# Graph network with routed experts: the second edge list sorted first, with the first list's count and the layernorm laid beside the sorts

**Profile.** The page is one execution under the profiler, slowest core; times in us unless marked ns, Lnnn a source line. Parts: engine busy times, 40 slices in busy tenths (PEclk is TensorE's granted clock), DMA queues, the critical chain, the costliest instruction groups (busy, mean ns, idle before and its releaser), DMA issues. The chain is left out here.

```text
span 7539.7 us, 121420 instructions
## 1 busy us (share of the span) xinstructions
PE 5264.5 (70%) x33223; PEld 3817.7 (51%) x33224; DVE 4594.3 (61%) x11222; ACT 1419.1 (19%) x3237; POOL 4339.4 (58%) x5208
## 2 busy tenths in 40 slices
PE   1787888785255555655655545999999999899940
PEld 1786666664144444444444444555555555477730
DVE  3967777653755555555555455565555555677777
ACT  0002333332000000000000001222222222166630
POOL 0003888787377777777777712666555565456640
PEclk9999888765577777777777666999999999899965
DMA  1001222111533333333333686111111112711128
GB/s 45 0 0 50 64 60 64 60 59 50 173 104 104 104 104 104 104 104 104 104 104 104 91 152 135 38 37 37 37 37 31 37 37 37 31 41 41 41 95 328
DMA packets 356018, 574.78 MB, mean 76 GB/s; under 512 B 100018, under 2 KB 259248, under 8 KB 347162
## 3 DMA queue, kind: packets, MB, share of 16 engines
q0 software_dynamic: 153984, 270.69, 17.6%
q1 hardware_dynamic: 123828, 236.42, 9.5%
q10 hardware_dynamic: 77922, 64.19, 2.6%
HBM read 458.15 MB, written 112.87 MB: 76 GB/s over the span
## 5 line engine op out<-in xcount | busy, mean ns | idle before, releaser
L983 POOL DMA_INDIRECT ns_got<-xs_d,ns_index x1880 | 1803.2, 959 | 693.5 <-issue 551.5
L1006 PE MATMUL ns_part<-ns_got,ns_spread 128*128 128x256 f32 x3760 | 1370.3, 543 | 1167.7 <-DMA ns_got<-xs_d,ns_index 1012.6
L1006 PEld LDWEIGHTS ns_part<-ns_got,ns_spread 128*128 128x128 f32 x3760 | 1045.6, 285 | 1492.3 <-issue 1229.2
L1288 POOL DMA_INDIRECT am_got<-tab_d,am_index x1192 | 1138.3, 955 | 1013.4 <-ACT am_index L1303 680.3
L1028 DVE TENSOR_TENSOR agg<-agg,ns_part 128x256 f32 x1880 | 792.0, 421 | 1110.0 <-PE ns_part L1006 996.8
L1413 DVE TENSOR_REDUCE am_most<-am_spread 128x4 f32<-128x512 f32 x1192 | 805.1, 690 | 785.5 <-PE am_spread L1349 666.9
L1789 PE MATMUL ex_h_ps<-ex_ut,ex_w 128*128 128x256 f32 x2368 | 732.1, 436 | 0.0
L722 POOL DMA_INDIRECT rec_gnn<-g_grains,g_index x468 | 579.5, 1238 | 214.8 <-issue 142.0
L1809 PE MATMUL ex_y_ps<-ex_w,ex_hid 128*128 128x256 f32 x2368 | 675.7, 408 | 0.6 <-ACT ex_hid L1800 0.6
L1349 PE MATMUL am_spread<-am_side_t,am_head 36*128 36x512 bf16 x1192 | 478.6, 402 | 82.5 <-DVE am_most L1413 82.2
L1789 PEld LDWEIGHTS ex_h_ps<-ex_ut,ex_w 128*128 128x128 f32 x2368 | 437.1, 205 | 186.2 <-issue 144.9
(11 more groups left out here) (333 smaller groups left out, 8026.9 us busy)
## 6 DMA issues: line engine op xcount, KB each, us to landing
co_y<-y_d SPq DMA_DIRECT2D x14, 3584.0 KB, 13.9
g_keys<-bucket_gnn SPq DMA_DIRECT2D x52, 792.0 KB
y_d<-ex_y SPq DMA_DIRECT2D x49, 768.0 KB, 4.2
ns_got<-xs_d,ns_index POOLq DMA_INDIRECT x1880, 2.8
g_keys<-bucket_gat SPq DMA_DIRECT2D x32, 792.0 KB
am_got<-tab_d,am_index POOLq DMA_INDIRECT x1192
xs_d<-sl_out ACTq DMA_DIRECT2D x14, 896.0 KB, 6.1
x_d<-rt_x ACTq DMA_DIRECT2D x14, 896.0 KB, 6.3
```

The lines of the kernel that those rows point to most:

```text
L983: pool.indirect_dma_start(got[:, slot, g], None, xs_d, bass.IndirectOffsetOnAxis(ap=index[:, slot, g:g + 1], axis=0)).then_inc(gathered[sl ...
L1006: pe.matmul(part[:, g, 0:D], spread[:, slot % 2, g], got[:, slot, g], start=True, stop=True).then_inc(multiplied, 1)
L1288: pool.indirect_dma_start(got[:, slot, g, 0:TABW], None, tab_d, bass.IndirectOffsetOnAxis(ap=index[:, slot, g:g + 1], axis=0)).then_inc(ga ...
```

**Timings so far.**

| what | value |
|---|---|
| time, median of 3 runs | 7563.01 us (7561.09 to 7571.57) |
| profiled execution: its own time, its span | 7541.48 us, 7539.7 us |
| busy over the span: TensorE, VectorE, ScalarE, GpSimd | 5264.5, 4594.3, 1419.1, 4339.4 us |
| granted TensorE clock over the span | 0.818 of full speed |
| counts | about 150 to 605 us of the span |
| starts of both lists | about 605 to 650 us |
| both sorts | about 650 to 1868 us |
| turning of records and layernorm | about 1868 to 2008 us |

**Reference program.**

```python
def _layernorm(x, axis=-1, eps=1e-05):
    m = jnp.mean(x, axis=axis, keepdims=True)
    v = jnp.var(x, axis=axis, keepdims=True)
    return (x - m) / jnp.sqrt(v + eps)

def reference(x, src, dst, edge_weight, ..., L0_ffn_edge_index):      # x: 12500 x 256, 212500 edges
    def _L0_gnn_ref(x, row, col, values, out_norm, in_norm):
        msg = (out_norm * x)[col] * values[:, None]
        return in_norm * jax.ops.segment_sum(msg, row, num_segments=12500)
    def _forward(x, edge_index, ...):                                 # 131072 more edges
        h = x @ W_gat                                                 # 4 heads x 4 experts
        ...                                                           # softmax over each node's edges, sum of messages
        ...                                                           # top 2 of 4 experts, two-layer FFN of each, gated
    deg = jnp.maximum(jax.ops.segment_sum(jnp.ones(dst.shape), dst, num_segments=12500), 1.0)
    deg_isqrt = deg ** (-0.5)
    x = x + _L0_gnn_ref(_layernorm(x), src, dst, edge_weight, deg_isqrt[:, None], deg_isqrt[:, None])
    x = x + _L0_ffn_ref(_layernorm(x)[None], ..., L0_ffn_edge_index)[0]
    return x
```

**Patch.** The kernel calls in this order: `count_edges` of the second list alone; `sort_grains` with the second list first and the first list behind it; `turn_records`, which is what `scaled_layernorm` did to the records (now one list loaded by GpSimd's queue and the other by SyncE's); `neighbour_sum`. The first list's count and degrees are made by `EdgeTally` inside the second list's sort: 52 columns a block, in two halves of 26, in one buffer of their own. The layernorm is `SortedLayernorm`, inside the first list's sort: four tiles for every two blocks, in that same buffer, in place, with the scaling on ScalarE. The start positions of each list are worked out just ahead of its own sort and no longer both ahead of the first. The comparisons that make `match` and `one_lane` are cut into four instructions each.

```diff
@@ build @@
-                count_edges(nc, gnn, gat, tile_of_edge, planes["gnn"], tally, dis, C)
-                sort_grains(nc, (gnn, gat), planes, tally, bucket_d, rec_d, chunk_tile, C)
+                count_edges(nc, gat, tile_of_edge["gat"], tally["gat"], C)
+                sort_grains(nc, gat, gnn, tile_of_edge["gnn"], planes, tally, bucket_d, rec_d, chunk_tile, x, xs_d, dis, C)
...
-                scaled_layernorm(nc, x, xs_d, dis, (gnn, gat), rec_d, rec, C)
+                turn_records(nc, (gnn, gat), rec_d, rec, C)
@@ new: class EdgeTally @@
+    def code(self, dve, digit, block, h):
+        cols = bass.ds(block * self.cols + h * self.half, self.half)
...
+        wait(dve, self.counted, 2 * block + h)
+        for one, digits, source, n in ((self.one_bin, digit[:, 0:BINS], self.tile_of_edge[:, cols], BINS),
+                                       (self.one_hi, self.digit_hi[:], self.planes[:, 0, cols], NT),
+                                       (self.one_lo, digit[:], self.planes[:, 1, cols], P)):
+            dve.tensor_tensor(one, no(digits), of(source, n), ALU.is_equal).then_inc(self.coded, 1)
...
+    def count(self, pe, ps, block, h):
...
+        pe.wait_ge(self.coded, 6 * block + 3 * h + 3)
+        for c in range(self.half):
+            at = 128 + (1 - h) * self.half + c
+            pe.matmul(ps[0:BINS, at:at + 1], self.one_bin[:, c // 2, :, c % 2], self.C["ones_b"][:], start=True, stop=True)
+        for c in range(self.half):
+            last = pe.matmul(ps[:, 192 + h * NT:192 + (h + 1) * NT], self.one_lo[:, c // 2, :, c % 2],
+                             self.one_hi[:, c // 2, :, c % 2], start=(c == 0), stop=(c == self.half - 1))
+        last.then_inc(self.counted, 1)
+
+    def take(self, dve, ps, step):
+        halves = [h for h, block in ((1, step - 1), (0, step)) if self.inside(block)]
...
+        dve.wait_ge(self.counted, done)
...
+        dve.tensor_copy(self.tally[0:BINS, bass.ds(first, self.half * len(halves))], ps[0:BINS, n:n + self.half * len(halves)]
+                        ).then_inc(self.tallied, 1)
+        for k, h in enumerate(halves):
+            dve.wait_ge(self.tallied, 3 * step + k if 1 in halves else 1)
+            dve.tensor_tensor(self.degree[:], self.degree[:], ps[:, 192 + h * NT:192 + (h + 1) * NT], ALU.add
+                              ).then_inc(self.tallied, 1)
@@ new: class SortedLayernorm @@
+    def moments(self, dve, j, slot, turn):
...
+        for k in range(n):
+            dve.bn_stats(self.stats[:, k], self.x[:, slot, k]).then_inc(self.seen, 1)
...
+    def apply(self, act, j, slot):
+        act.wait_ge(self.scaling, 3 * j + 3)
+        for k in range(self.tiles(j)):
+            act.activation(self.x[:, slot, k], self.x[:, slot, k], ACT.Identity, bias=self.shift[:, k:k + 1],
+                           scale=self.scale[:, k:k + 1]).then_inc(self.normed, 1)
@@ sort_grains, TensorE @@
+                if s is gat:
+                    wait(pe, placed, 2 * (step - 1))
+                    edges.room_in(pe, step)
+                    edges.count(pe, place_ps[:, slot % 2], step - 1, 1)
                 if due(step):
-                    pe.wait_ge(matched, step + 1)
                     wait(pe, placed, 2 * (step - 1))
                     for g in range(GROUPS + 2):
+                        if g == GROUPS and s is gat:
+                            edges.count(pe, place_ps[:, slot % 2], step, 0)
                         if g < GROUPS:
+                            pe.wait_ge(matched, PIECES * step + g * PIECES // GROUPS + 1)
@@ sort_grains, VectorE @@
-                    ts(match[0:B, slot % 2], keys[0:B, slot % 2], pidx[0:B, 0:1], None, ALU.is_equal).then_inc(matched, 1)
+                    for c in range(0, BLOCK_EDGES, BLOCK_EDGES // PIECES):
+                        part = slice(c, c + BLOCK_EDGES // PIECES)
+                        ts(match[0:B, slot % 2, part], keys[0:B, slot % 2, part], pidx[0:B, 0:1], None, ALU.is_equal
+                           ).then_inc(matched, 1)
...
+                    if s is gat:
+                        edges.code(dve, digit, step, 0)
...
-                    tt(one_lane[:, k % 2], digit[:].unsqueeze(1).to_broadcast([P, HALF, P, 2]),
-                       lane[:].rearrange("p (a b) -> p a b", b=2).unsqueeze(2).to_broadcast([P, HALF, P, 2]),
-                       ALU.is_equal).then_inc(coded, 1)
+                    for c in range(0, HALF, HALF // PIECES):
+                        part = slice(c, c + HALF // PIECES)
+                        last = tt(one_lane[:, k % 2, part], digit[:].unsqueeze(1).to_broadcast([P, HALF // PIECES, P, 2]),
+                                  lane[:].rearrange("p (a b) -> p a b", b=2)[:, part].unsqueeze(2)
+                                  .to_broadcast([P, HALF // PIECES, P, 2]), ALU.is_equal)
+                    last.then_inc(coded, 1)
...
+                if s is gat:
+                    edges.take(dve, place_ps[:, k % 2], m)
+                if due(step) and s is gat:
+                    edges.code(dve, digit, step, 1)
+                if s is gnn:
+                    norm_steps(step - at.first_block, slot, i, dve=dve)
```

More of the change, by code:

```diff
@@ L351, in keep, with turn_records @@
             last.then_inc(self.kept, 1)
[L354 to L356 removed]
+def turn_records(nc, lists, rec_d, rec, C):
     with ExitStack() as ctx:
         records = [RecordTurn(nc, ctx, s, rec_d[s.name], rec[s.name]) for s in lists]
[L359 to L371, removed]
@@ L372, in scaled_layernorm, with _ @@
         block = ctx.enter_context(nc.Block())
+        @block.gpsimd
+        def _(pool):
+            records[0].load(pool)
         @block.sync
         def _(sp):
[L376 to L420, removed]
+            records[1].load(sp)
         @block.tensor
@@ L516, in _, with count_edges @@
                 pe.transpose(pt[:, b % 2, 0:P], hi[:, b * P:(b + 1) * P], C["ident"][:]).then_inc(turned, 1)
-def count_edges(nc, gnn, gat, tile_of_edge, planes, tally, dis, C):
-    lists = (gnn, gat)
-    steps = [s.cols // COUNTED for s in lists]
+def count_edges(nc, s, tile_of_edge, tally, C):
+    steps = s.cols // COUNTED
+    PAIRS = COUNTED // 2
     with ExitStack() as ctx:
@@ L603, in _, with __init__, prepare, inside @@
-            run_steps(pe, steps[1], gat_body)
-        @block.scalar
-        def _(act):
-            act.wait_ge(clipped, 1)
-            act.activation(root[:], deg[:], ACT.Sqrt).then_inc(rooted, 1)
+            run_steps(pe, steps, body)
+class EdgeTally:
+    def __init__(self, nc, ctx, s, blocks, tile_of_edge, planes, tally, dis, C):
+        sb = lambda n, sh, dt: ctx.enter_context(nc.sbuf_tensor(f"et_{n}", sh, dt))
+        sem = lambda n: ctx.enter_context(nc.semaphore(f"et_{n}"))
+        self.s, self.tile_of_edge, self.planes, self.tally, self.dis, self.C = s, tile_of_edge, planes, tally, dis, C
+        self.blocks, self.cols = blocks, s.cols // blocks
+        self.half = self.cols // 2
+        self.pairs = self.half // 2
+        assert self.cols * blocks == s.cols and self.pairs * 4 == self.cols and self.cols <= 64
+        sizes = [self.pairs * 2 * n for n in (BINS, NT, P)]
+        self.room = sb("room", [P, sum(sizes)], BF16)
+        place = [sum(sizes[:k]) for k in range(4)]
+        self.one_bin, self.one_hi, self.one_lo = (
+            self.room[:, place[k]:place[k + 1]].rearrange("p (a n b) -> p a n b", a=self.pairs, b=2) for k in range(3))
+        self.digit_hi = sb("digit_hi", [P, NT, 2], BF16)
+        self.degree = sb("degree", [P, NT], F32)
+        self.root = sb("root", [P, NT], F32)
+        self.coded, self.counted, self.tallied, self.clipped, self.rooted, self.made = (
+            sem(n) for n in ("coded", "counted", "tallied", "clipped", "rooted", "made"))
+    def prepare(self, dve, digit):
+        dve.tensor_scalar(self.digit_hi[:], digit[:, 0:NT], float(P), None, ALU.mult).then_inc(self.made, 1)
+        dve.memset(self.degree[:], 0.0).then_inc(self.made, 1)
+        dve.wait_ge(self.made, 2)
+    def code(self, dve, digit, block, h):
+        cols = bass.ds(block * self.cols + h * self.half, self.half)
+        of = lambda ap, n: ap.rearrange("p (a b) -> p a b", b=2).unsqueeze(2).to_broadcast([P, self.pairs, n, 2])
+        no = lambda ap: ap.unsqueeze(1).to_broadcast([P, self.pairs, ap.shape[1], 2])
+        wait(dve, self.counted, 2 * block + h)
[3 more added lines that the diff above has]
+            dve.tensor_tensor(one, no(digits), of(source, n), ALU.is_equal).then_inc(self.coded, 1)
+    def inside(self, block):
+        return not isinstance(block, int) or 0 <= block < self.blocks
+    def room_in(self, pe, step):
+        wait(pe, self.tallied, 3 * step - 4)
+    def count(self, pe, ps, block, h):
+        if not self.inside(block):
+            return
+        pe.wait_ge(self.coded, 6 * block + 3 * h + 3)
[8 more added lines that the diff above has]
+        halves = [h for h, block in ((1, step - 1), (0, step)) if self.inside(block)]
```

(151 more changed lines are left out.)

114 lines of the change are left out of this document (37 added, 77 removed).

**Forecast.** VectorE was taken to bound the first list's count, TensorE the second's, GpSimd's scatters the second list's sort. The terms -302 + 340 - 15 + 20 - 103 = -60 us gave 7500 us, between 7415 and 7595 us 8 times in 10.

**Effect.**

| | before | changed |
|---|---|---|
| median | 7563.89 us (7561.09 to 7571.57, 4 runs) | 7330.22 us (7323.65 to 7343.4, 4 runs) |
| profiled execution | 7541.48 us | 7343.4 us |

What follows compares the result with a forecast made beforehand.

Steps and rivals of the forecast that it cites:

- What leaves the front: Ahead of the sorts: the first list's count, bounded by VectorE's comparisons, leaves the path, -302 us.
- What it costs beside the sort: Second list's sort: with the first list's comparisons and matmuls a block takes 24.5 us, not 13.9, +340 us over 32 blocks.
- Long comparisons: First list's sort: GpSimd loses time under long VectorE comparisons, so cutting them into four pieces gives some back, -15 us.
- The strongest way to the other side: Second list's sort: uncut new comparisons of 1.6 to 2 us hold GpSimd up, 28 us a block, about 7610 us; slower 0.20.
- Between the sorts: Between the two sorts: working out the first list's starts there and refilling the pipeline cost +20 us.
- The layernorm: After the sorts: the layernorm moves into the first list's sort, only the turning of records stays, -103 us.

**Why the prediction was wrong: the way was right, the size was a quarter.**

Predicted were 7500 us (7415 to 7595) and measured 7330.22 us. The main cause of the gain is that three pieces of work stopped adding to the path, each shown by a run that put one back into the changed kernel: the layernorm behind the sorts again, 109.5 us more; the long comparisons as one instruction again, 57.7 us more; the first list counted in front again, 40.7 us more (by the start of the first gather in the traces 108.4, 57.1 and 47.0 us). Put on in turn, the steps make up the 230.0 us to the first gather: the comparisons cut into four in the kernel before and nothing else, -99.6 us; then the second list first and the layernorm beside the first list's sort, -83.4 us; then the count beside the second list's sort, -47.0 us. The largest single saving is the layernorm's, and the cut comparisons come next.

The main cause of the miss is one price. The matmuls that count edges were priced at 0.13 us each and took 0.07 us on average beside the sort (239.8 us busy for 3328), so the count costs 208 us there and not 340 us. With 208 the same sum gives -192 us, or 7371 us.

- **What leaves the front.** Said: 302 us for the first list's count. Right: putting it back moved the first `match`, where the sorts begin, by 306.2 us.
- **What it costs beside the sort: the step that failed.** Said: TensorE needs 12 us a block and 13 us more for 104 matmuls at 0.13 us, VectorE at least 18 us, and with the waits a block takes 24.5 us and not 13.9 us, +340 us. Measured: 20 to 20.5 us a block in the steady part, +178.2 us over the second list's scatters and +29.4 us before the first of them, +208 us in all. The sum for VectorE was right: 2 x 4.87 us of comparisons and 0.75 us to take the sums over, busy 90 to 93 of 100 us, or some 18.7 us a block. The sum for TensorE was not. In a half block of the trace the 26 matmuls of one column took 1.42 us and the 26 of 98 columns 2.09 us; over the whole list the two kinds kept TensorE busy for 107.0 and 132.8 us, so 104 took 7.0 to 7.5 us. The price of 0.13 us had been read from the second list's count ahead of the sorts, a loop in which each matmul's place comes from a register. With fixed places in that loop, in two banks in turn, a matmul took 89 ns, the first `match` came 48.5 us earlier and the kernel took 7278.34 us; beside the sort the places are fixed too. What is left is most likely the clock: beside the sort the same matmuls follow each other at 87 ns where the granted clock was 0.50 (16 of 64 counts of 26 columns) and at 49 ns where it was 1.00 (the other 48), and 87 ns is the pace of that loop, for which the trace has no clock record. TensorE was busy 80 to 82 of 100 us, some 16.5 us a block where 25 us were forecast, and VectorE waited only 1.6 us at a time for it (39.6 us in 25 waits).
- **Long comparisons.** Said: a long comparison on VectorE holds up the scatter that GpSimd runs beside it, and four pieces give 15 us back in the first list's sort. The mechanism was right and the size was off: its scatters' mean fell from 1238 to 1114 ns and their span by 55.1 us, from 720.8 to 665.7 us; with the comparisons uncut in the changed kernel, it was 726.0 us. Nine scatters a block and 52 blocks turn 0.124 us into 58 us. The prediction had looked at one held scatter and given no working for its 15 us: 3.09 - 0.97 = 2.1 us a block under `one_lane` alone is 110 us in 52 blocks, of which about half came back. In the kernel before, where both sorts are paced by scatters, the pieces alone took 99.6 us off the path, 46.0 us in the first list's sort and 49.6 us in the second's. In the changed kernel the second list's sort is paced by VectorE and TensorE, so there they bring nothing: uncut, its scatters span 630.1 us and cut 629.3 us.
- **The strongest way to the other side** was that the new comparisons, uncut (1.5 to 1.9 us each as measured), hold GpSimd up until a block takes 28 us. They do hold it up (scatters beside them took 1.1 to 1.7 us against 0.97 us), but GpSimd idles 7.1 us in such a block, so the block did not get longer by it.
- **Between the sorts.** Said: +20 us for the starts in the middle and the refilling. Measured: +54.0 us between the sorts (58.6 us from the last scatter of one to the first of the other, and 4.6 us before) and -22.3 us in front, where one list's starts are now worked out and not two: +31.7 us. 16.5 us of the 58.6 us is VectorE's wait for numbers that GpSimd writes behind all scatters of the second list.
- **The layernorm.** Said: -103 us. Right: -108.0 us, and with the layernorm put back behind the sorts the kernel took 109.5 us more. That run also put the loads of both lists' records back on one queue, a part that was not measured by itself. Beside the sort the layernorm is free, since GpSimd sets the pace: the first list's scatters span 665.7 us with it and 670.9 us without.

In sum: -306.2 + 208 - 55.1 + 31.7 - 108.0 = -230 us, where -302 + 340 - 15 + 20 - 103 = -60 us was forecast. 132 of the 170 us between them lie in the cost of the count beside the second list's sort and 40 us in the cut comparisons.

**What to carry to other kernels.**

When work is moved beside a stage that waits, work out each engine's busy time a step with prices from instructions of the same form, with the same addressing and at the same granted clock, and then ask which engine or which pair sets the step; here one price from a loop with another addressing, and most likely a lower clock, cost most of the forecast. The granted clock of a row ahead of the trace's first clock record is no measurement. Where GpSimd's indirect DMAs set the pace, short comparisons on VectorE can be worth more than the same work in one long instruction: try the cut alone first, for it is a small edit, and alone it took 87.9 us off the kernel before. Where GpSimd does not set the pace, it brought nothing. When two stages share a buffer, look at what the second stage's first write then stands behind: here it was the last scatter of the first stage, and VectorE waited 16.5 us.

**What the runs showed of the hardware.**

- A scatter by GpSimd took 0.96 to 0.97 us when nothing was in its way, and up to 3.09 us when a bf16 comparison of 2.28 us ran on VectorE. With the same comparison as four instructions (2.49 to 2.55 us in all) the longest scatter of that sort took 1.56 us in the kernel before with the pieces alone, and the mean of all 288 fell from 1266 to 1094 ns. So GpSimd seems to get in between instructions. The Trainium skill, "SBUF — State Buffer", section "SBUF: two separate sides", has a rule for this: when a VectorE instruction uses two ports, or has two inputs in SBUF and GpSimd's instruction reads SBUF, the port pair that the two engines share is locked for the whole instruction and the other engine blocks. The traces fit the rule, by these numbers; that the port is the cause, and not something else that lasts as long as the instruction, no run here shows.
- Matmuls of one column with 99 columns of weights took 133 ns each with a place worked out in a register and 89 ns with a fixed place in the same loop. The fixed places were also in two banks in turn, which no run separates from the register. Beside the sort, with fixed places, they followed each other at 87 ns where the granted clock was 0.50 (1.2 GHz) and at 49 ns where it was 1.00 (2.4 GHz).
- The profile's granted clock ahead of the first clock record (346.8 us in the changed kernel) is printed as 1.00 in every row, though the loop with fixed places ran there at the 87 ns of the lower level.
- The stretch whose pace two engines set by waiting for each other did not get shorter when VectorE had 0.65 us a block less to do: 630.1 us against 629.3 us, with more of TensorE's counts of 26 columns at the slow pace, 22 of 64 against 16.
